# Half of the feed-forward's up-product for both token tiles at once, in fp32r with high and low parts

## Chip, cores and metric

The kernel runs on the 8 cores of one Trainium2 chip. Each core computes one batch row by itself; no core sends to another. The metric is the device time of the slowest core in microseconds, and a version's time is the median of its runs.

## What is computed

One decoder layer with norms behind each block, in fp32, on 256 tokens of 256 features per core:

```python
x = _layernorm(x + attention(x))               # 16 heads of 16, 4 key heads, rotary, causal
x = _layernorm(x + cross_attention(x, ctx))    # 64 context tokens, masked; delta normed by itself
# feed-forward
routing_weights, _ = top_k(x @ gate_w, 2)
h = square(relu(x @ up_w))                     # 256 -> 1024
y = h @ down_w + (x @ expert_weight) * routing_weights.sum(-1)
x = _layernorm(x + layernorm(y, gamma, beta))
```

## The kernel before

Tokens are two tiles of 128 (`t` = 0, 1), features are `C` = 2 chunks of 128. Every engine (TensorE, ScalarE, VectorE, GpSimd, SyncE) has its own instruction list, written out by hand in order, and semaphores tie them: `._wait_ge(sem, n)` holds an instruction, and all behind it on its engine, until the count is there. All input comes by DMAs issued by SyncE at the start; `wup` (1 MB, the up weights) and `wdn` are the last ones, and no transfer of input is left after about 24 us.

Three stages follow each other: attention, cross-attention, feed-forward. Tile 0 goes ahead of tile 1, and their steps alternate in each engine's list.

Steps by name, in the order in which they are used. `scores_for_max`, `turn_q_max`, `scores`, `exps`, `row_max`: attention scores in two passes. `sums`, `values`, `project_out`, `stats("r1")`, `first_norm`, `turn_x1`, `keep_features(x1T, ..)`: attention's result, its norm, and its transpose, which ScalarE copies from a bank. `project_xq`, `cross_scores`, `cross_exps`, `clip`, `cross_sums`, `cross_values`, `bias_xout`, `project_xout`: cross-attention. `stats("delta")`, `delta_scaled`, `second_residual`, `stats("r2")`, `spread`, `inverse_variance`, `root("r2")` and `second_norm`: VectorE's two norms in a row (with one power on GpSimd and, for tile 1, one square root on ScalarE) which give `x2`. `turn_x2(t)` transposes it on TensorE, `keep_features(x2T, ..)` copies it to SBUF.

The feed-forward (lines 685 to 733): `ffn_up(t, quarter)`, L703, makes hidden units 256 at a time with fp32 matmuls, stationary 128 units of `wup`, moving 128 tokens of `x2T`. A tile has four quarters; two fill the bank `tile_a[t]`, two the bank `tile_b[t]`. `relu(t, half)` (ScalarE) and `square_units` (VectorE) give `h`; `square_high` (ScalarE) and `square_low_p` or `square_low_v` (GpSimd for tile 0, VectorE for tile 1) split it in `h_hi` and `h_lo`, both fp32r. `ffn_down_hi` and `ffn_down_lo` multiply by `wdn_hi` and `wdn_lo` with fp32r matmuls of 256 columns (L716, L730). `expert(t)`, L691, is the expert and gate product with the same kind of parts, from `x2T_hi` and `x2T_lo`, which `x2_high(t)` (ScalarE, a copy) and `x2_low(t)` (VectorE, L1205, a subtraction of two SBUF tensors) make. The parts of the weights are made once: `expert_high`, `down_high(pair)` on ScalarE (L857 is the line of its `copy`), `expert_low(c)`, `down_low(j)` on GpSimd (L349 is the line of its subtraction). `top_two`, `route_weight`, `third_sum` and two more norms end the layer. `keep_warm(n)` issues n small matmuls of no use (L428), so that TensorE isn't idle.

The order around the up-product on TensorE:

```python
cross_sums(1); cross_values(1); turn_x2(0); project_xout(1, 0); project_xout(1, 1)
ffn_up(0, 0); ffn_up(0, 1); ffn_up(0, 2); ffn_up(0, 3)
turn_x2(1); ffn_down_hi(0, 0)
ffn_up(1, 0); ffn_up(1, 1); ffn_up(1, 2); ffn_up(1, 3)
ffn_down_lo(0, 0); ffn_down_hi(0, 1); expert(0); ...
```

## Time and profile before

| | us |
|---|---|
| median of 3 runs (69.57 to 69.76) | 69.72 |
| the profiled execution | 70.18 |
| its span on core 0, the slowest (others 67.5 to 68.3) | 68.5 |
| TensorE busy, matmul | 59.6 (87%) |
| VectorE busy | 47.8 (70%) |
| ScalarE busy | 34.4 (50%) |
| GpSimd busy | 30.4 (44%) |

The median is over separate executions. The profiled execution is one of its own; its span runs from the first to the last instruction, and about 1.7 us lie around it. In the profile's rows PE is TensorE, PEld its weight loads, ACT ScalarE, DVE VectorE, POOL GpSimd. Matmuls are pipelined: a matmul's record is longer than the step to the next one, so the step between starts tells what a matmul costs in a row of them. An fp32 matmul leaves two records.

### The profile page before, as it was taken

The page shows a single profiled execution, that of the slowest core. Times are in us where ns is not written, and L with a number is a line of the kernel's source. Part 1 is how long each engine was busy: PE and PEld are TensorE (multiplying, and loading weights), DVE is VectorE, ACT ScalarE, POOL GpSimd, SP SyncE. Part 2 cuts the span into 40 slices and gives each one's busy share as a digit, 9 for nine tenths or more (in the row PEclk, how much of TensorE's full clock was granted, in tenths as well). Part 3 has the DMA queues.
Part 4 walks back from the last instruction along what each step waited for, and adds up shares of the span by engine and source line. Part 5 has one row for each costly group of instructions (what it writes and reads, how often), then busy time and mean ns, then how long its engine had stood idle before and what let it go on. Part 6 is the DMA issues. An engine that isn't in the chain of part 4 may idle for free.

```text
span 68.5 us, 1581 instructions; the slowest of 8 cores (67.5 to 68.5 us)
## 1 busy us (share of the span) xinstructions
PE 59.6 (87%) x565; PEld 48.8 (71%) x565; DVE 47.8 (70%) x140; ACT 34.4 (50%) x82; POOL 30.4 (44%) x58
## 2 busy tenths in 40 slices
PE   1999999999998999998998988989999999995000
PEld 1999999798764547545567856969998999993000
DVE  3770667799999047377798677783888729988840
ACT  0600286949589999995170034219359456220010
POOL 5910343000049995969204540397339991033200
PEclk9999999999999999999999999999999999999955
DMA  0779999999995100000000000000000000000012
GB/s 0 205 220 192 267 263 291 316 314 324 334 344 220 43 5 0 0 10 0 0 0 0 14 0 0 0 0 10 0 0 0 0 0 0 0 0 0 0 66 87
DMA packets 1593, 6.04 MB, mean 88 GB/s; under 512 B 177, under 2 KB 690, under 8 KB 1330
## 3 DMA queue, kind: packets, MB, share of 16 engines
q1 hardware_dynamic: 1584, 5.94, 28.7%
q8 instruction: 4, 0.07, 0.4%
q14 instruction: 3, 0.02, 0.1%
q10 hardware_dynamic: 2, 0.00, 0.0%
HBM read 5.68 MB, written 0.26 MB: 87 GB/s over the span
## 4 chain that ended last, share of the span: by engine, by line
PE 57%; ACT 17%; DVE 15%; issue 4%; POOLq 1%; POOL 1%; DVEq 0%
PE bank_warm L428 7%; ACT probs L916 6%; PE tile_a L703 6%; PE tile_b L703 5%; PE tile_b L594 3%; ACT wdn_hi L857 3%; PE tile_a L528 3%; DVE bn L1109 2%; PE bank_s L551 2%; PE tile_a L455 2%; PE tile_b L528 2%; PE bank_s L455 2%; ACT k_bd L904 2%; PE bank_s L647 2%; DVE sx L1158 2%
## 5 line engine op out<-in xcount | busy, mean ns | idle before, releaser
L338 POOL TENSOR_SCALAR_AFFINE_SELECT probs<-probs 128x512 f32<-128x512 f32 x8 | 5.0, 634 | 9.5 <-ACT probs L916 9.4
L428 PE MATMUL bank_warm<-warm 128*128 128x128 bf16 x55 | 5.3, 273 | 1.4 <-DVE warm L1267 1.4
L349 POOL TENSOR_TENSOR wdn_lo<-wdn,wdn_hi 128x256 fp32r<-128x256 f32 x8 | 6.3, 812 | 0.5 <-ACT wdn_hi L857 0.5
L916 ACT ACTIVATE probs<-bank_s 128x512 f32<-128x512 f32 x10 | 5.7, 603 | 1.2 <-PE bank_s L551 1.1
L330 POOL TENSOR_TENSOR rstd_r<-mv_r,neghalf 128x1 f32<-128x1 f32 x4 | 2.2, 550 | 8.4 <-DVE mv_r L1120 8.3
L428 PEld LDWEIGHTS bank_warm<-warm 128*128 128x128 bf16 x55 | 4.6, 126 | 1.6 <-DVE warm L1267 1.4
L1162 DVE RECIPROCAL rec<-tile_b 128x128 f32<-128x128 f32 x4 | 3.7, 940 | 2.8 <-PE tile_b L560 2.8
L373 POOL TENSOR_TENSOR x_beta<-x,late 128x256 f32<-128x256 f32 x4 | 2.9, 731 | 3.4 <-DVE x L1128 3.4
L1103 DVE TENSOR_REDUCE q_stk<-tile_a 128x2 fp32r<-128x512 f32 (+1 forms) x6 | 4.1, 689 | 0.4
L319 POOL TENSOR_TENSOR rot_s<-qk,first 128x96 f32<-128x96 f32 (+1 forms) x4 | 1.9, 466 | 5.6 <-ACT qk L857 5.6
L551 PE MATMUL bank_s<-qT,kz 128*128 128x512 f32 x10 | 4.2, 456 | 0.2 <-ACT probs L916 0.2
L1103 DVE TENSOR_REDUCE q_stk<-tile_b 128x2 fp32r<-128x512 f32 (+1 forms) x6 | 4.1, 688 | 0.0
L703 PE MATMUL tile_a<-x2T,wup 128*128 128x128 f32 x32 | 4.0, 278 | 0.0
L703 PEld LDWEIGHTS tile_a<-x2T,wup 128*128 128x128 f32 x32 | 3.8, 192 | 0.2 <-ACT x2T L857 0.2
L703 PE MATMUL tile_b<-x2T,wup 128*128 128x128 f32 x32 | 3.9, 275 | 0.0
L1109 DVE BATCH_NORM_STATS2 bn<-tile_b 128x6 f32<-128x256 f32 x4 | 1.7, 430 | 2.9 <-PE tile_b L594 2.9
L703 PEld LDWEIGHTS tile_b<-x2T,wup 128*128 128x128 f32 x32 | 3.7, 192 | 0.0
L1047 DVE TENSOR_TENSOR rot_c<-qk,first 128x192 f32<-128x192 f32 (+1 forms) x4 | 1.3, 352 | 2.7 <-ACT qk L857 2.7
L560 PE MATMUL tile_b<-probs,ones_pad 128*32 128x256 f32 x48 | 3.2, 385 | 0.0
L560 PE MATMUL tile_a<-probs,v_pad 128*32 128x256 f32 x48 | 3.2, 381 | 0.0
L349 POOL TENSOR_TENSOR h_lo<-probs,h_hi 128x256 fp32r<-128x256 f32 x4 | 2.8, 736 | 0.0
L528 PE MATMUL tile_a<-kz,qT 128*128 128x256 f32 (+1 forms) x8 | 2.8, 386 | 0.0
(200 smaller groups left out, 183.3 us busy)
## 6 DMA issues: line engine op xcount, KB each, us to landing
wup<-up_dram SPq DMA_DIRECT2D x1, 1024.0 KB, 15.9
wdn<-down_dram SPq DMA_DIRECT2D x1, 1024.0 KB, 18.1
late<-late_dram SPq DMA_DIRECT2D x1, 776.0 KB, 14.6
proj<-proj_dram SPq DMA_DIRECT2D x1, 768.0 KB, 11.4
ctx_pack<-ctx_dram SPq DMA_DIRECT2D x1, 643.5 KB, 7.9
early<-early_dram SPq DMA_DIRECT2D x1, 640.5 KB, 9.8
first<-first_dram SPq DMA_DIRECT2D x1, 352.0 KB, 3.4
out_dram<-out_sb SPq DMA_DIRECT2D x2, 128.0 KB, 2.2
```

The source lines that it names most:

```text
L338: pool.affine_select(out=tile, in_=tile, compare_op=ALU.is_ge, fill=0.0, base=0, pattern=[[0, R], [1, P]], channel_multiplier=-1)._wait_ge ...
L349: return pool.tensor_tensor(lo, whole, hi.bitcast(F32), ALU.subtract)
L373: pool.tensor_tensor(dst[:, t, :], src[:, t, :], row(beta), ALU.add)._wait_ge(done, t + 1).then_inc(dst_done, 1)
L428: filler = nc.tensor.matmul(bank_warm[:, 0:P], warm[:, :], warm[:, :], start=True, stop=True)
L528: part = nc.tensor.matmul(blocks[:, 2 * i:2 * i + 2, :], qT[:, gp, t, r * P:(r + 1) * P], kz[:, 2 * gp:2 * gp + 2, 0:keys], start=(i == 0) ...
L551: nc.tensor.matmul(out_bank[:, :], kz[:, g, kt * P:(kt + 1) * P], qT[:, g // 2, t, :], start=True, stop=True)._wait_ge(qmT_kept, 2 * t + g ...
L560: last = nc.tensor.matmul(out_bank[PAIR * g:PAIR * (g + 1), 0:C * P].rearrange("p (c q) -> p c q", q=P), weights(kt, g)[:, DH * (1 - odd): ...
L703: last = nc.tensor.matmul(up_units(t, j, j + 1), wup[:, c, j * P:(j + 1) * P], x2T[:, t, c, :], start=(c == 0), stop=(c == C - 1))
L916: nc.scalar.activation(probs[:, g, t + kt, :], exp_banks[n][:, :], ACT.Exp, scale=SCALE)._wait_ge(st_done, n + 1).then_inc(exp_done, 1)
L1103: nc.vector.tensor_reduce(q_stk[:, t, first:first + heads, AT_MAX], max_banks[n][:, :].rearrange("p (r k) -> p r k", k=keys), AX.X, ALU.ma ...
L1109: sums = nc.vector.bn_stats(bn[:, NORMS.index(name), t, 0:6], rows_of(name, t))
L1162: nc.vector.reciprocal(rec[:, t, c, :], tile_b[t][:, c * P:(c + 1) * P])._wait_ge(sum_done, t + 1).then_inc(rec_done, 1)
```

## The change

Hidden units 512 to 1023 of both tiles are now made together: `ffn_up_both(quarter)` takes 256 columns (both tiles' tokens) for each 128 units, with three fp32r matmuls per chunk (high by high, high by low, low by high) in place of one fp32 matmul per chunk and tile. It writes the two banks `tile_b`, each now holding two unit groups of both tiles. The parts `wup_hi` and `wup_lo` lie in the space of `q_stk`, which is free after attention; `up_high(half)` on ScalarE makes the one, `up_low(half, c)` on GpSimd the other. `relu` now covers the first half alone, and `relu_both(quarter)` a quarter of both tiles.

With it the order of the instructions changes on all four engines, from the first projection on. The diff's core (cut: renamed semaphores, the reorders ahead of cross-attention on TensorE and VectorE but for one example, and the callers whose count changes):

```diff
@@ -134,6 +134,8 @@
             return qk_rot[:, t, columns].rearrange("p (h e) -> p h e", e=DH)
 
         q_stk = sb("q_stk", [P, NT, H, STACK], F32R)
+        wup_hi, wup_lo = [q_stk[:, t, :, :].rearrange("p h s -> p (h s)").rearrange("p (c n) -> p c n", c=C)
+                          for t in range(NT)]
         k_stk = sb("k_stk", [P, NT, G, STACK], F32R)
         v_pad = sb("v_pad", [P, NT, G, 3 * DH])
...
@@ -201,8 +203,10 @@
         exp_before = [None, None, 0, 1, 2, 3, 4, 5, None, None, 6, 7]
         bank_ctx_v, bank_ctx_k = bank_warm[:, 0:D], bank_warm[:, D:D + C * S2]
 
-        def up_units(t, j0, j1):
-            return (tile_a, tile_b)[j0 // 4][t][:, (j0 % 4) * P:(j0 % 4 + j1 - j0) * P]
+        def up_units(t, quarter):
+            if quarter < 2:
+                return tile_a[t][:, 2 * quarter * P:(2 * quarter + 2) * P].rearrange("p (j q) -> p j q", q=P)
+            return tile_b[quarter - 2][:, :].rearrange("p (j t q) -> p j t q", t=NT, q=P)[:, :, t, :]
 
         def rows_of(name, t):
...
@@ -264,14 +271,17 @@
         root_done = {n: sem("root_done_" + n) for n in BY_SQRT}
         recip_var = {n: sb("recip_var_" + n, [P, 1]) for n in BY_SQRT}
 
+        def relu_ready(t, quarter):
+            return (relu_done[t], 1) if quarter < 2 else (relu_both_done, quarter - 1)
+
         def inverse_ready(name, t):
...
@@ -356,15 +366,20 @@
                 left(weg_lo[:, c, :], weg[:, c, :],
                      weg_hi[:, c, :])._wait_ge(weg_hi_done, 1).then_inc(weg_lo_done, 1)
 
+            def up_low(half, c):
+                units = slice(half * D, (half + 1) * D)
+                left(wup_lo[:, c, units], wup[:, c, INTER // 2 + half * D:INTER // 2 + (half + 1) * D],
+                     wup_hi[:, c, units])._wait_ge(wup_hi_done, half + 1).then_inc(wup_lo_done, 1)
+
             def down_low(j):
                 left(wdn_lo[:, j, :], wdn[:, j, :],
                      wdn_hi[:, j, :])._wait_ge(wdn_hi_done, j // 2 + 1).then_inc(wdn_lo_done, 1)
...
             x_plus_bias()
             xbo_low(0)
             causal(6)
             causal(7)
+            inverse_root("r1", 0)
             xbo_low(1)
-            inverse_root("r1", 0)
+            up_low(0, 0)
             down_low(0)
-            down_low(1)
-            down_low(2)
-            down_low(3)
+            up_low(0, 1)
+            expert_low(0)
             inverse_root("r1", 1)
+            expert_low(1)
             plus_beta(x1_beta, x1, "x_beta", 0, x1_done, x1b_done)
             plus_beta(x1_beta, x1, "x_beta", 1, x1_done, x1b_done)
             inverse_root("delta", 0)
             inverse_root("r2", 0)
+            down_low(1)
+            down_low(2)
+            down_low(3)
+            inverse_root("delta", 1)
+            down_low(4)
+            down_low(5)
             plus_beta(x2_beta, x2, "f_beta", 0, x2_done, x2b_done)
-            expert_low(0)
-            down_low(4)
-            expert_low(1)
-            inverse_root("delta", 1)
+            up_low(1, 0)
+            down_low(6)
+            up_low(1, 1)
+            down_low(7)
             plus_beta(x2_beta, x2, "f_beta", 1, x2_done, x2b_done)
-            down_low(5)
-            down_low(6)
-            down_low(7)
             square_low_p(0, 0)
...
@@ -700,11 +719,29 @@
                     pe.wait_ge(up_in, 16)
                 for j in (2 * quarter, 2 * quarter + 1):
                     for c in range(C):
-                        last = nc.tensor.matmul(up_units(t, j, j + 1), wup[:, c, j * P:(j + 1) * P], x2T[:, t, c, :],
-                                                start=(c == 0), stop=(c == C - 1))
+                        last = nc.tensor.matmul(up_units(t, quarter)[:, j % 2, :], wup[:, c, j * P:(j + 1) * P],
+                                                x2T[:, t, c, :], start=(c == 0), stop=(c == C - 1))
                         if j == 2 * quarter and c == 0:
                             last._wait_ge(x2T_kept, t + 1)
-                last.then_inc(up_done, 1)
+                if quarter == 1:
+                    last.then_inc(up_done[t], 1)
+
+            def ffn_up_both(quarter):
+                half = quarter - 2
+                pe.wait_ge(wup_hi_done, half + 1)
+                pe.wait_ge(wup_lo_done, C * (half + 1))
+                if quarter == 2:
+                    pe.wait_ge(x2_hi_done, NT)
+                for i in range(2):
+                    units = slice((2 * half + i) * P, (2 * half + i + 1) * P)
+                    for c in range(C):
+                        for w, feat in ((wup_hi, x2T_hi), (wup_hi, x2T_lo), (wup_lo, x2T_hi)):
+                            last = nc.tensor.matmul(tile_b[half][:, 2 * i * P:2 * (i + 1) * P], w[:, c, units],
+                                                    feat[:, :, c, :], start=(c == 0 and w is wup_hi and feat is x2T_hi),
+                                                    stop=(c == C - 1 and w is wup_lo))
+                            if quarter == 2 and i == 0 and c == 0 and w is wup_hi and feat is x2T_hi:
+                                last._wait_ge(x2_lo_done, NT)
+                last.then_inc(up_both_done, 1)
 
             def ffn_down_hi(t, quarter):
...
@@ -745,14 +782,14 @@
             project_qkv(0, 1)
             bias_rows(1, 1)
             project_qkv(1, 0)
+            turn_q(0, 0)
+            turn_k(0)
             project_qkv(1, 1)
-            turn_k(0)
-            turn_q(0, 0)
-            turn_q(0, 1)
             project_ctx()
             scores_for_max(0)
+            turn_q(0, 1)
+            turn_q(1, 0)
...
@@ -804,8 +841,8 @@
             cross_values(0)
             bias_xout(0)
             keep_warm(5)
+            turn_x1(1)
             project_xout(0, 0)
-            turn_x1(1)
             project_xout(0, 1)
             project_xq(1, 0)
             project_xq(1, 1)
@@ -814,27 +851,25 @@
             cross_scores(1, 2)
             cross_scores(1, 3)
             keep_warm(5)
-            bias_xout(1)
             keep_warm(6)
             keep_warm(8)
             cross_sums(1)
             cross_values(1)
-            turn_x2(0)
+            bias_xout(1)
             project_xout(1, 0)
             project_xout(1, 1)
+            turn_x2(0)
             ffn_up(0, 0)
             ffn_up(0, 1)
-            ffn_up(0, 2)
-            ffn_up(0, 3)
+            expert(0)
             turn_x2(1)
-            ffn_down_hi(0, 0)
             ffn_up(1, 0)
             ffn_up(1, 1)
-            ffn_up(1, 2)
-            ffn_up(1, 3)
+            ffn_up_both(2)
+            ffn_up_both(3)
+            ffn_down_hi(0, 0)
             ffn_down_lo(0, 0)
             ffn_down_hi(0, 1)
-            expert(0)
             ffn_down_hi(0, 2)
             ffn_down_hi(0, 3)
             ffn_down_lo(0, 1)
...
@@ -929,10 +964,19 @@
                                      bank_sx(t, u)[:, 0:C * P], ACT.Exp,
                                      scale=SCALE)._wait_ge(sx_done, 4 * t + u + 1).then_inc(xexp_done, 1)
 
-            def relu(t, half):
-                nc.scalar.activation(relu_u[:, t, 4 * half:4 * half + 4, :].rearrange("p j q -> p (j q)"),
-                                     (tile_a, tile_b)[half][t][:, :],
-                                     ACT.Relu)._wait_ge(up_done, 4 * t + 2 * half + 2).then_inc(relu_done, 1)
+            def relu(t):
+                nc.scalar.activation(relu_u[:, t, 0:4, :].rearrange("p j q -> p (j q)"), tile_a[t][:, :],
+                                     ACT.Relu)._wait_ge(up_done[t], 1).then_inc(relu_done[t], 1)
+
+            def relu_both(quarter):
+                nc.scalar.activation(relu_u[:, :, 2 * quarter:2 * quarter + 2, :].rearrange("p t j q -> p j t q"),
+                                     tile_b[quarter - 2][:, :].rearrange("p (j t q) -> p j t q", t=NT, q=P),
+                                     ACT.Relu)._wait_ge(up_both_done, quarter - 1).then_inc(relu_both_done, 1)
+
+            def up_high(half):
...
@@ -988,22 +1032,21 @@
             exps(3)
             exps(4)
             exps(5)
+            up_high(0)
             keep_q_max(1, 1)
-            keep_ctx_keys()
+            exps(6)
+            up_high(1)
             xbo_high(0)
-            exps(6)
             exps(7)
             exps(8)
             exps(9)
-            xbo_high(1)
+            keep_ctx_keys()
             bo_high()
             exps(10)
             exps(11)
+            xbo_high(1)
             expert_high()
             down_high(0)
-            down_high(1)
-            down_high(2)
-            down_high(3)
             keep_features(x1T, tile_a, 0, x1T_done, x1T_kept)
             keep_xq_a(0)
             cross_exps(0, 0)
@@ -1012,29 +1055,32 @@
             cross_exps(0, 3)
             keep_features(x1T, tile_a, 1, x1T_done, x1T_kept)
             keep_xq_a(1)
+            down_high(1)
             cross_exps(1, 0)
             cross_exps(1, 1)
             cross_exps(1, 2)
             cross_exps(1, 3)
+            prime_root()
             keep_features(x2T, tile_a, 0, x2T_done, x2T_kept)
-            prime_root()
-            relu(0, 0)
+            x2_high(0)
+            down_high(2)
+            down_high(3)
             root("r2")
-            x2_high(0)
+            relu(0)
+            keep_features(x2T, tile_a, 1, x2T_done, x2T_kept)
+            x2_high(1)
+            keep_expert(0)
             square_high(0, 0)
-            keep_features(x2T, tile_a, 1, x2T_done, x2T_kept)
-            relu(0, 1)
-            x2_high(1)
             square_high(0, 1)
+            relu(1)
+            relu_both(2)
             square_high(0, 2)
-            square_high(0, 3)
-            relu(1, 0)
-            relu(1, 1)
+            relu_both(3)
             square_high(1, 0)
             square_high(1, 1)
+            square_high(0, 3)
             square_high(1, 2)
             square_high(1, 3)
-            keep_expert(0)
             keep_expert(1)
             routed_high()
             root("r4")
...
             def square_units(t, quarter):
                 units = slice(2 * quarter, 2 * quarter + 2)
-                nc.vector.tensor_tensor(h[:, t, units, :].rearrange("p j q -> p (j q)"),
-                                        up_units(t, 2 * quarter, 2 * quarter + 2),
-                                        relu_u[:, t, units, :].rearrange("p j q -> p (j q)"),
-                                        ALU.mult)._wait_ge(relu_done, 2 * t + quarter // 2 + 1).then_inc(h_done, 1)
+                nc.vector.tensor_tensor(h[:, t, units, :], up_units(t, quarter), relu_u[:, t, units, :],
+                                        ALU.mult)._wait_ge(*relu_ready(t, quarter)).then_inc(h_done[t], 1)
 
             def square_low_v(t, quarter):
...
             weighted_x(1, 0)
             stats("delta", 0)
             spread("delta", 0)
+            keep_xq_v(1)
             delta_scaled(0)
-            keep_xq_v(1)
             second_residual(0)
-            stats("r2", 0)
             clip(1, 0)
             clip(1, 1)
             clip(1, 2)
+            clip(1, 3)
+            stats("r2", 0)
             spread("r2", 0)
-            clip(1, 3)
-            second_norm(0)
             inverse_xsums(1)
             weighted_x(0, 1)
             weighted_x(1, 1)
+            second_norm(0)
             stats("delta", 1)
             spread("delta", 1)
             delta_scaled(1)
             second_residual(1)
+            x2_low(0)
             stats("r2", 1)
             spread("r2", 1)
             inverse_variance("r2")
             second_norm(1)
             square_units(0, 0)
-            x2_low(0)
+            top_two(0)
             square_units(0, 1)
             x2_low(1)
+            square_units(1, 0)
+            square_units(1, 1)
```

Of the reorders that are not shown, on VectorE `turn_sin(t, part)` goes ahead of `turn_cos`, `scaled_bias`, `scaled_weights` and `bo_low` move to other places, and `first_norm(1)` goes ahead of `weighted_x(0, 0)`.

## Rows read from the trace of the kernel before

**Rows 1.** The page: engines, and tenths of 40 slices (1.71 us each).

```profile
PE 59.6 (87%) x565; PEld 48.8 (71%) x565; DVE 47.8 (70%) x140; ACT 34.4 (50%) x82; POOL 30.4 (44%) x58
...
PE   1999999999998999998998988989999999995000
...
PEclk9999999999999999999999999999999999999955
```

**Rows 2.** Chain of waits, merged, core 0: start us, us, what.

```profile
29.37 2.08 ACT wdn_hi L857 x4
31.45 0.28 ACT x1T L857
...
31.77 0.71 PE tile_b L612 x4
...
39.08 0.22 PE tile_a L433 x2
...
43.33 0.80 PE bank_warm L428 x14
44.13 0.62 PE bank_s L647 x16
...
46.18 1.13 PE tile_b L594 x4
```

**Rows 3.** Timeline, 30 to 44 us, core 0: start us, us, what [idle before].

```profile
30.44 1.07 PE L560 MATMUL tile_b<-probs,ones_pad 128*32 128x256 f32 x16
...
38.24 0.54 DVE L1128 TENSOR_SCALAR x<-tile_b,mv_r,rstd_r 128x256 f32<-128x256 f32 x1
...
42.92 0.41 ACT L928 ACTIVATE sx<-bank_s 128x256 f32<-128x256 f32 x1
...
43.46 0.31 DVE L1158 TENSOR_SCALAR sx<-sx,hi_clip 128x256 f32<-128x256 f32 x1
```

**Rows 4.** Timeline, 47 to 62.6 us, core 0.

```profile
47.35 0.43 DVE L1109 BATCH_NORM_STATS2 bn<-tile_b 128x6 f32<-128x256 f32 x1 [1.03 <-PE tile_b L594]
...
49.20 0.43 DVE L1109 BATCH_NORM_STATS2 bn<-r 128x6 f32<-128x256 f32 x1
...
50.32 0.41 DVE L1128 TENSOR_SCALAR x<-r,mv_r,rstd_r 128x256 f32<-128x256 f32 x1 [0.27 <-ACT rstd_r L863]
...
50.79 0.44 PE L433 MATMUL tile_a<-ident,x 128*128 128x128 f32 x2
...
51.26 0.38 ACT L857 ACTIVATE x2T<-tile_a 128x256 f32<-128x256 f32 x1 [0.36 <-PE tile_a L433]
...
51.70 2.05 PE L703 MATMUL tile_a<-x2T,wup 128*128 128x128 f32 x16
...
55.30 0.48 PE L730 MATMUL bank_warm<-wdn_hi,h_lo 128*128 128x256 f32 x2
...
55.58 0.60 ACT L933 ACTIVATE probs<-tile_b 128x512 f32<-128x512 f32 x1 [1.19 <-PE tile_b L703]
...
62.15 0.40 PE L730 MATMUL bank_kt<-wdn_hi,h_lo 128*128 128x256 f32 x2
```

**Rows 5.** Matmuls: one group by form, and two rows of the timeline.

```profile
L703 PE MATMUL tile_b<-x2T,wup 128*128 128x128 f32 x32 | 3.9, 275 | 0.0
...
56.82 0.29 PE L716 MATMUL bank_warm<-wdn_hi,h_hi 128*128 128x256 f32 x1
...
56.95 0.28 PE L716 MATMUL bank_warm<-wdn_lo,h_hi 128*128 128x256 f32 x1
```

**Rows 6.** Timeline and groups of subtractions: GpSimd and VectorE side by side.

```profile
50.81 0.74 POOL L373 TENSOR_TENSOR x_beta<-x,late 128x256 f32<-128x256 f32 x1 [2.17 <-DVE x L1128]
...
50.98 0.85 DVE L1205 TENSOR_TENSOR x2T_lo<-x2T,x2T_hi 128x256 fp32r<-128x256 f32 x1
...
52.47 0.92 DVE L1205 TENSOR_TENSOR x2T_lo<-x2T,x2T_hi 128x256 fp32r<-128x256 f32 x1 [0.30 <-ACT x2T_hi L857]
...
L1201 DVE TENSOR_TENSOR h_lo<-probs,h_hi 128x256 fp32r<-128x256 f32 x4 | 1.6, 420 | 1.4 <-ACT h_hi L955 1.4
...
29.93 0.48 DVE L1260 TENSOR_SCALAR xwo_rs<-proj,rs 128x512 f32<-128x512 f32 x1
...
L349 POOL TENSOR_TENSOR wdn_lo<-wdn,wdn_hi x8: 726/730/1035, 30.0 to 53.1; 128x256 fp32r<-128x256 f32 x8
```

More of the change, by code:

```diff
@@ L389, in _ @@
             causal(4)
+            keep_v(0)
+            keep_v(1)
             causal(5)
@@ L764, in _ @@
             scores(0)
+            scores_for_max(7)
             turn_q_max(0, 1)
-            scores_for_max(7)
+            scores(1)
             scores_for_max(8)
-            scores(1)
+            scores_for_max(9)
             scores(2)
-            scores_for_max(9)
             turn_q_max(1, 0)
@@ L1290, in _ @@
             dve.wait_ge(qkv_in[0], 16)
+            turn_sin(0, 0)
             turn_cos(0, 0)
-            turn_sin(0, 0)
             turn_add(0, 0)
+            split_lo(0, 0)
+            split_k_lo(0)
             turn_cos(0, 1)
-            split_k_lo(0)
+            turn_cos(1, 0)
             turn_sin(0, 1)
             turn_add(0, 1)
-            split_lo(0, 0)
+            turn_sin(1, 0)
+            turn_add(1, 0)
             split_lo(0, 1)
-            turn_sin(1, 0)
-            turn_cos(1, 0)
+            split_lo(1, 0)
+            turn_sin(1, 1)
             turn_cos(1, 1)
-            turn_add(1, 0)
-            split_k_lo(1)
-            turn_sin(1, 1)
             turn_add(1, 1)
             clip_bounds()
-            split_lo(1, 0)
+            row_max(0)
+            split_k_lo(1)
             split_lo(1, 1)
-            row_max(0)
+            bias_halves()
             row_max(1)
-            scaled_bias()
             row_max(2)
-            bias_halves()
             row_max(3)
@@ L1329, in _ @@
             spread("r1", 0)
+            scaled_weights()
             first_norm(0)
-            scaled_weights()
             keep_ctx_values()
+            bo_low()
             inverse_sums(0, 1)
@@ L1345, in _ @@
             inverse_xsums(0)
+            first_norm(1)
             weighted_x(0, 0)
-            first_norm(1)
             weighted_x(1, 0)
```

58 lines of the change are left out of this document (29 added, 29 removed).

## Prediction, made before the changed kernel was run

> **What bounds the kernel now.** I read the page first. TensorE is busy for 87% of the span at the full granted clock until its work ends [rows 1], so it is the candidate, but a busy share says nothing about a stage. So I read the chain of waits next [rows 2], and then the timeline around each place where the diff moves something [rows 3, 4]. The reader is to see three stretches.
>
> First, from 21.4 to 31.7 us the chain runs through ScalarE: it empties score banks, makes high parts of weights, and only then copies `x1T` of tile 0. Second, from 31.8 to 47.3 it zigzags between TensorE, ScalarE and VectorE through the cross-attention of two tiles. Third, from 47.3 to 62.55 it is TensorE without a gap: up-product of tile 0, `turn_x2(1)`, up-product of tile 1, down-products. Behind it lies a tail of VectorE and GpSimd work (last norms, store), which starts from TensorE's last matmul; the diff leaves it as it is.
>
> The point X matters most: the start of `ffn_up(1, 0)`, at 51.70 [rows 4]. By X the kernel before has already issued all 32 records of tile 0's up-product (16 matmuls, an fp32 matmul has two records) and `ffn_down_hi(0, 0)`. From X it runs dense: 3.60 us of up-product to 55.30, then 7.25 us to the end of the last matmul (62.15 + 0.40) [rows 4]. That is 10.85 us from X to the end.
>
> **The matmuls themselves.** An fp32 matmul of 128 columns issues in 0.225 us: 32 records fill the 3.60 us between 51.70 and 55.30, so 0.1125 a record, two to a matmul [rows 4, 5]. An fp32r matmul of 256 columns issues every 0.12 us (56.82 to 56.95, and 7 of them in 0.84) [rows 5]. The diff takes 16 fp32 matmuls (3.60 us) away and adds 24 fp32r ones (2.88 us). TensorE's own work shrinks by 0.72 us. That is all the arithmetic gives.
>
> **But it is moved behind X.** A matmul over both tiles can't start before `x2T` of tile 1 exists. After the change the work from X on is: `ffn_up(1, 0..1)`, 8 fp32 matmuls, 1.80; `ffn_up_both(2)` and `(3)`, 24 at 0.12, 2.88; then the old rest of 7.25 with `expert(0)` (6 matmuls) gone forward and `ffn_down_hi(0, 0)` (4) come in, 7.25 - 0.24 = 7.01. Sum 11.69 against 10.85: +0.84 us behind X. Ahead of X only 1.80 of up-product, `expert(0)` (0.72) and a turn (0.2) are left in a stretch of 4.4 us, so TensorE idles there. The gain of 0.72 lies in a stretch where TensorE now waits, and the change pays only if X comes at least 0.84 us earlier.
>
> **Where X goes: upstream.** (a) ScalarE. Of four `down_high` (0.52 each) ahead of the `x1T` copy one is left, and two `up_high` of the same 512 elements come in, so 0.52 less [rows 2]. The copy could start at 30.9, but the next user, `project_xq(0, 0)`, is queued behind `sums(1, 0)`, which runs from 30.44 for 1.07 [rows 3]: it starts at 31.50 and not 31.77. Gain 0.27. (b) `first_norm(1)` (38.24 to 38.78) goes ahead of `weighted_x(0, 0)`, and `turn_x1(1)`, at 39.08 in the chain between two halves of `project_xout(0)`, ahead of both [rows 2, 3]: another 0.12, so 0.39. (c) The last clip ends at 43.77, but `cross_sums(1)` starts at 44.06 to 44.13, behind 14 fillers of 0.80 us and `bias_xout(1)` [rows 2, 3]. The last exponential ends at 43.33 (42.92 + 0.41) [rows 3]; 0.39 earlier is 42.94. With the bias moved behind `cross_values(1)` and the clip no longer behind `spread("r2", 0)`, the last clip (0.31) follows at once and `cross_sums(1)` starts at 43.35, against 44.06 to 44.13. So `project_xout(1)` ends near 46.55 instead of 47.31: X gains 0.75.
>
> The early reorders (heads turned before the second projection, `turn_sin` before `turn_cos`) leave the set of TensorE work ahead of the last `scores_for_max` as it was; walking both queues I find each input ready by 0.1 us or more. I take zero, with 0.3 either way. The table load that `prime_root` triggers and the new GpSimd `up_low` work fall into idle time of ScalarE and GpSimd; the second half of `up_low` ends near 53.1 (six GpSimd instructions of 0.73 and some 0.6 of holds from 48.1), ahead of its use at 55. Uncovered, each `up_low` would cost 0.73.
>
> **Where X goes: the norm.** The diff puts `x2_low(0)` between `second_residual(1)` and `stats("r2", 1)`, that is, into VectorE's chain to X (statistics at 47.35 and 49.20, the norm at 50.32, the turn at 50.79, the copy at 51.26, then X) [rows 4]. Its price depends on GpSimd. The same form of subtraction took 0.42 us where GpSimd was idle or almost, but both `x2_low` took 0.85 and 0.92, each started just after a GpSimd instruction, and the GpSimd one that followed took longer too (the group's median is 0.73, its longest 1.035) [rows 6]. After the change ScalarE copies `x2T` of tile 0 when `project_xout(1)` is over (to 47.25), then makes `x2T_hi` (0.4) and `down_high(2)` (0.52): from 48.1 GpSimd has `down_low(4)` and what follows it queued without a pause until 54, and `second_residual(1)` ends at 48.4. So I take the dear price: 0.85 less the 0.05 by which it overlaps its follower, 0.80. The cheap one is 0.37. `second_norm(1)` reads SBUF alone as well. No row shows such an operation held, but `scaled_weights`, such an operation, starts at 29.93 beside the first `wdn_lo` at 30.0, and 1.035 is that one's time, so it does hold GpSimd [rows 6]; the bounds are 0 and one GpSimd instruction, 0.73, and I take 0.20.
>
> The Trainium skill (page "SBUF — State Buffer", section "Who interferes with whom") says that a VectorE operation with two SBUF inputs, or in a two-port mode, and a GpSimd one that reads SBUF exclude each other for a whole instruction. The trace agrees, with the two subtractions of 0.85 and 0.92 beside 0.42 [rows 6]. By the page `second_norm(1)` is held too, up to the full 0.73 that the high bound has, and the sum below would be 1.89; read as if only two-input operations were held, it would be 1.16.
>
> X moves by -0.75 + 0.80 + 0.20 = +0.25 us.
>
> **Behind X.** `top_two(0)` now stands on VectorE ahead of `square_units(0, 1)` and `x2_low(1)`, and waits for `keep_expert(0)`, which ScalarE does after `x2T` and `x2_high(1)`. Copy ends at X - 0.06, two ScalarE operations of 0.4 that overlap by 0.1 reach X + 0.7, `top_two` and `square_units` X + 1.2, `x2_low(1)` X + 1.6 free or X + 2.05 held. TensorE has 1.80 to do and then needs it. Stall 0 to 0.3, I take 0.15. What is queued behind it is all of TensorE's rest. Later `square_high(0, 3)` stands behind `relu_both(3)` and two squares: the relu starts 0.28 after the last issue (55.30 to 55.58) [rows 4], the high part is there 1.80 after it, and TensorE wants it after 14 matmuls, 1.68. Stall 0.12, between 0 and 0.3.
>
> **Sum.** +0.84 + 0.25 + 0.15 + 0.12 = +1.36 us. The profiled execution took 70.18 us (span 68.5), 0.46 above the median of 69.72; I carry the difference to the median: 69.72 + 1.36 = 71.1 us. With all low bounds it is 0.84 - 0.75 + 0.37 = +0.46 (70.2), with all high ones 0.84 - 0.75 + 0.95 + 0.73 + 0.30 + 0.30 = +2.07 (71.8).
>
> **Rivals.** *No hold between VectorE and GpSimd* (chance 0.14): `x2_low(0)` costs 0.37, `second_norm(1)` and the stall behind X nothing. 0.84 - 0.75 + 0.37 + 0.12 = +0.58, 70.3 us. For it: GpSimd's phase may by luck leave gaps. Against: both rows of this very operation.
>
> *The front moves further than I see* (0.20, the case of the other side): the reordered attention brings all of the second tile's chain forward. It decides at one number: what project_xout(1) gains. I have 0.75; at 2.11 it is even with everything else as forecast, at 1.33 where the first rival holds too. In this trace it would have to come from the 9.5 to 31 us stretch, where TensorE and ScalarE alternate as bounds. For it: 9 of the span's 68 us are reordered on all four engines there, and I walked them with durations that hide small bubbles between matmuls. Against: the busy row shows no gap of TensorE up to 21 us [rows 1]. With a gain of 1.7 and no holds: -0.37, 69.35 us. Of its chance 0.07 falls within 0.3%.
>
> *TensorE's clock falls in the new gaps* (0.05): gaps of 0.4 to 0.8 us between 46.8 and X. The row of the granted clock shows full speed through every gap ahead of 62 us and a fall to half only after the last matmul [rows 1]. If `ffn_up(1, 0..1)` ran at the lower of the two levels, its 1.80 us would double on top of the forecast: 71.1 + 1.8 = 72.9 us.
>
> **Numbers.** Forecast 0.61, the rivals 0.14, 0.20, 0.05. About 0.3% (0.2 us) is what a measurement of this kernel can tell from no change. Slower by more: 0.61 + 0.14 + 0.05 = 0.80; within: 0.07; faster: 0.20 - 0.07 = 0.13. The range takes the bounds of the forecast and the first rival and reaches towards the second: 69.7 to 71.8.
>
> **What would show it.** In the profile after: `ffn_up_both` at 0.12 a matmul, 24 of them (step right at 2.9 us in all); `project_xout(1)` ending near 46.6; `x2_low(0)` at 0.8 or more between residual and statistics; X near 51.95; TensorE idle by 1 us or more between 47 and X; a stall ahead of the first `ffn_up_both`; the last matmul near 63.9. I am wrong if X comes before 50.9, if `x2_low(0)` takes 0.4, or if TensorE's rest behind X is shorter than 11.5.

## The result, and the profile after

The change makes the kernel slower. The median is 70.88 us (70.72 to 78.58, 7 runs) against 69.72 (69.39 to 69.82, 7 runs); the ratio is 1.0161, 95% interval 1.0132 to 1.0191, that is 0.92 to 1.33 us. The long runs at the upper end are disturbed ones, with a lowered clock on whole dies, and the ratio leaves them out. The profiled execution took 70.72 us (span 69.1, core 1).

The page after has TensorE busy for less time than before, and at full clock to the end of its work [rows 1]. The digits of its row (second line, 40 slices of 1.73 us) show a hole that was not there: 4 tenths in slice 30, that is 50.1 to 51.8 us, just ahead of X, and 7 in slice 28 (46.6 to 48.4 us):

```profile
PE 59.0 (85%) x557; PEld 47.8 (69%) x557; DVE 48.2 (70%) x140; ACT 35.6 (52%) x84; POOL 33.2 (48%) x62
...
PE   2999999999999999999979978987949999997000
...
PEclk9999999999999999999999999999999999999998
```

The chain of waits after (start us, us, what). Each step answers to one of [rows 2]: `project_xq(0)` starts at 31.48 (31.77), `turn_x1(1)` at 38.15 (39.08), `cross_sums(1)` at 43.05 (44.13) and `project_xout(1)` at 45.17 (46.18), to end at 46.32 instead of 47.31. The new front brings 1.0 us:

```profile
31.48 0.64 PE tile_b L631 x4
...
38.15 0.28 PE tile_a L452 x2
...
43.05 0.69 PE bank_s L666 x16
...
45.17 1.15 PE tile_b L613 x4
```

The timeline after from there. To be seen: the statistics of tile 1's delta at 46.34, where [rows 4] have 47.35; `x2_low(0)` (L1249) at 48.07 beside a GpSimd subtraction that began at 47.99, and 0.95 long; the next statistics at 48.94; the norm at 50.06, the turn at 50.52, the copy at 51.00; X, the start of `ffn_up(1, 0)` (L722), at 51.43 against 51.70. Then `top_two(0)` (L1257) waits 1.18 us for ScalarE, `x2_low(1)` follows it, and `ffn_up_both(2)` (L739) starts at 53.45, though TensorE's own row would reach it at 51.43 + 1.80 = 53.23. The down-product begins at 56.41, has one step of 0.24 (57.94 to 58.18) among its steps of 0.12, and the last matmul ends at 63.06 + 0.40 = 63.46, against 62.55:

```profile
46.34 0.43 DVE L1155 BATCH_NORM_STATS2 bn<-tile_b 128x6 f32<-128x256 f32 x1 [0.62 <-PE tile_b L613]
...
47.67 0.48 DVE L1188 SCALAR_TENSOR_TENSOR r<-delta_g,rstd_delta,x_beta 128x256 f32<-128x256 f32 x1
47.99 1.62 POOL L359 TENSOR_TENSOR wdn_lo<-wdn,wdn_hi 128x256 fp32r<-128x256 f32 x2 [0.35 <-ACT wdn_hi L892]
48.07 0.95 DVE L1249 TENSOR_TENSOR x2T_lo<-x2T,x2T_hi 128x256 fp32r<-128x256 f32 x1
48.94 0.41 DVE L1155 BATCH_NORM_STATS2 bn<-r 128x6 f32<-128x256 f32 x1
...
49.57 0.73 POOL L388 TENSOR_TENSOR x_beta<-x,late 128x256 f32<-128x256 f32 x1
...
50.06 0.41 DVE L1174 TENSOR_SCALAR x<-r,mv_r,rstd_r 128x256 f32<-128x256 f32 x1 [0.27 <-ACT rstd_r L898]
...
50.52 0.44 PE L452 MATMUL tile_a<-ident,x 128*128 128x128 f32 x2 [0.44 <-DVE x L1174]
...
51.00 0.38 ACT L892 ACTIVATE x2T<-tile_a 128x256 f32<-128x256 f32 x1 [0.49 <-PE tile_a L452]
...
51.43 2.05 PE L722 MATMUL tile_a<-x2T,wup 128*128 128x128 f32 x16 [0.47 <-ACT x2T L892]
...
52.14 0.17 DVE L1257 MAX8 top<-moe 128x8 f32<-128x8 f32 x1 [1.18 <-ACT moe L892]
...
52.55 0.84 DVE L1249 TENSOR_TENSOR x2T_lo<-x2T,x2T_hi 128x256 fp32r<-128x256 f32 x1
...
53.45 0.38 PE L739 MATMUL tile_b<-x2T_hi,q_stk 128*128 128x256 f32 x1
...
56.41 0.28 PE L753 MATMUL bank_warm<-wdn_hi,h_hi 128*128 128x256 f32 x1
...
57.94 0.28 PE L753 MATMUL bank_warm<-wdn_lo,h_hi 128*128 128x256 f32 x1
...
58.18 0.38 PE L753 MATMUL bank_warm<-wdn_hi,h_hi 128*128 128x256 f32 x1
...
63.06 0.40 PE L767 MATMUL bank_kt<-wdn_hi,h_lo 128*128 128x256 f32 x2
```

The busy time of the stretch from the end of `project_xout(1)` to X, by windows; the columns are the length, busy us and number of instructions of TensorE, its weight loads, VectorE, ScalarE and GpSimd, then granted clock, DMA share and GB/s. TensorE works for 3.72 of 5.14 us, at the full granted clock of 1.00, that is at the 2.4 GHz level:

```profile
46.29:51.43 5.14, 3.72 (x27) 2.85 (x24) 4.00 (x10) 2.93 (x8) 4.01 (x7) 1.00 0.02 3
```

### The profile page after: what moved, and what is told of

Its sections match the earlier page's. It is cut to its first block, busy times and chain, and to the rows that moved or that the text cites. A ratio compares the mean times of both kernels' runs of the same rounds, so it can differ in the third digit from the quotient of the medians.

```text
span 69.1 us, 1576 instructions; the slowest of 8 cores (68.2 to 69.1 us)
## 1 busy us (share of the span) xinstructions
PE 59.0 (85%) x557; PEld 47.8 (69%) x557; DVE 48.2 (70%) x140; ACT 35.6 (52%) x84; POOL 33.2 (48%) x62
## 2 busy tenths in 40 slices
DMA packets 1593, 6.04 MB, mean 87 GB/s; under 512 B 177, under 2 KB 690, under 8 KB 1330
## 4 chain that ended last, share of the span: by engine, by line
PE 56%; DVE 24%; ACT 6%; issue 5%; POOL 3%; POOLq 1%; DVEq 0%
PE bank_warm L447 5%; PE tile_b L739 4%; PE tile_b L613 4%; PE bank_s L570 4%; DVE sx L1204 3%; DVE bn L1155 3%; PE bank_warm L753 3%; PE tile_a L722 3%; PE tile_b L579 3%; PE tile_a L579 3%; PE bank_kt L515 3%; PE tile_a L474 2%; PE tile_a L547 2%; PE bank_s L666 2%; POOL rstd_r L340 2%
## 5 line engine op out<-in xcount | busy, mean ns | idle before, releaser
L722 PE MATMUL tile_a<-x2T,wup 128*128 128x128 f32 x32 | 4.1, 281 | 0.9 <-ACT x2T L892 0.9
L722 PEld LDWEIGHTS tile_a<-x2T,wup 128*128 128x128 f32 x32 | 3.7, 192 | 1.4 <-ACT x2T L892 1.4
L739 PE MATMUL tile_b<-x2T_hi,q_stk 128*128 128x256 f32 x16 | 3.1, 289 | 0.0
L359 POOL TENSOR_TENSOR q_stk<-wup,q_stk 128x256 fp32r<-128x256 f32 x4 | 3.0, 743 | 0.0
L892 ACT ACTIVATE q_stk<-qk_rot 128x256 fp32r<-128x256 f32 x4 | 1.7, 414 | 2.4 <-DVE qk_rot L1112 2.4
```

The costliest lines, as they stand in the source:

```text
L359: return pool.tensor_tensor(lo, whole, hi.bitcast(F32), ALU.subtract)
L722: last = nc.tensor.matmul(up_units(t, quarter)[:, j % 2, :], wup[:, c, j * P:(j + 1) * P], x2T[:, t, c, :], start=(c == 0), stop=(c == C - 1))
L739: last = nc.tensor.matmul(tile_b[half][:, 2 * i * P:2 * (i + 1) * P], w[:, c, units], feat[:, :, c, :], start=(c == 0 and w is wup_hi and ...
```

## The experiments

All ratios are to the kernel before, measured beside it, with 95% intervals. For orientation: the changed kernel has 1.0161, and 0.001 is 0.07 us.

**Is the saving of the arithmetic real?** `ffn_up_both` with fp32 at the same place:

```diff
-                        for w, feat in ((wup_hi, x2T_hi), (wup_hi, x2T_lo), (wup_lo, x2T_hi)):
-                            last = nc.tensor.matmul(tile_b[half][...], w[:, c, units], feat[:, :, c, :], ...)
+                        last = nc.tensor.matmul(tile_b[half][...], wup[:, c, j * P:(j + 1) * P], x2T[:, :, c, :], ...)
```

> The changed kernel, with the 24 fp32r matmuls of ffn_up_both replaced by 8 fp32 ones of 256 columns on the whole wup and x2T; order, waits and the making of the parts are left as they are. Theory: the arithmetic does save what it should, 3.6 us against 2.96 in the profile after, so this is 0.64 slower than the changed kernel: ratio 1.025 (71.5 us). Rival (the stretch is bound by something else, the relu or the high parts): ratio 1.016 as it was.

Ratio 1.0246 (1.0227 to 1.0265), 71.68 us: 0.0085 or 0.59 us more than the changed kernel. The timeline of TensorE has the 16 records (L739) of the 8 matmuls, 3.72 us from the first start to the last end, and behind them the down-product (L753). From the first of the 16 to the second matmul of the down-product it is 57.16 - 53.49 = 3.67 us; in the changed kernel, with the 24 fp32r matmuls, it is 56.54 - 53.45 = 3.09, 0.58 less. The forecast saving was 0.72, the measured one 0.59. The loss is not in the matmuls.

```profile
53.49 3.72 PE L739 MATMUL tile_b<-x2T,wup 128*128 128x256 f32 x16
56.86 0.47 PE L753 MATMUL bank_warm<-wdn_hi,h_hi 128*128 128x256 f32 x1
57.16 0.28 PE L753 MATMUL bank_warm<-wdn_lo,h_hi 128*128 128x256 f32 x1
```

**Is the work behind X the loss?** Quarter 2 by tile again, in fp32:

```diff
             ffn_up(0, 1)
+            ffn_up_two(0)      # quarter 2 of tile 0, fp32, in tile_b[0]
             expert(0)
             turn_x2(1)
             ffn_up(1, 0)
             ffn_up(1, 1)
-            ffn_up_both(2)
+            ffn_up_two(1)      # quarter 2 of tile 1, fp32
             ffn_up_both(3)
```

> The changed kernel, with quarter 2 of the up-product again in fp32 by tile, tile 0's part ahead of turn_x2(1), where TensorE idles, tile 1's behind X, and quarter 3 for both at once in fp32r as the change has it. TensorE's work is 0.36 more in all. Theory (the loss is work behind X): behind X 0.90 stands in place of 1.44, and the stall of 0.22 for x2_low(1) is covered: 0.76 less, ratio 1.005 (70.1 us). Rival (total work counts): 0.36 more, ratio 1.021.

Ratio 1.0049 (1.0032 to 1.0066), 70.14 us: 0.78 us less than the changed kernel, though TensorE does more. The timeline, for X, the start of `ffn_up_two(1)` and the last matmuls, has X at 51.63 (this core began its feed-forward 0.2 later, 47.18), `ffn_up_two(1)` starts 1.89 behind it instead of 2.02, and from X to the last matmul's end it is 11.25 us, where the changed kernel has 63.46 - 51.43 = 12.03. The rival, by which total work counts, is out.

```profile
51.63 2.05 PE L722 MATMUL tile_a<-x2T,wup 128*128 128x128 f32 x16 [0.47 <-ACT x2T L900]
...
53.52 1.06 PE L732 MATMUL tile_b<-x2T,wup 128*128 128x128 f32 x8
...
62.48 0.40 PE L774 MATMUL bank_kt<-wdn_hi,h_lo 128*128 128x256 f32 x2
```

**What does x2_low(0) cost in the chain, and why?** First in the changed kernel, with GpSimd sent behind it:

```diff
             inverse_root("delta", 1)
+            pool.wait_ge(x2_lo_done, 1)
             down_low(4)
```

> The changed kernel, with GpSimd's down_low(4) waiting for x2_low(0). Theory (hold): x2_low(0) took 0.95 us there because GpSimd subtractions ran beside it; alone it takes 0.42, so X (the start of ffn_up(1, 0)) comes some 0.45 earlier, GpSimd is some 0.3 later and that is hidden. Ratio to the kernel before 1.010 (70.4 us). Rival (the subtraction is slow by itself at this place): x2_low(0) stays at 0.9, ratio 1.016 or a little more.

Ratio 1.0112 (1.0085 to 1.0138), 70.68 us. The subtraction (L1250) took 0.42 instead of 0.95, as the theory has it. But X came at 51.18, 0.25 earlier and not the 0.45 that I had expected: GpSimd's two subtractions from 48.64 put the second one beside `second_norm(1)` (L1175), which took 0.68 instead of 0.41. The hold moved to the next operation; half of the gain was lost to it.

```profile
48.08 0.42 DVE L1250 TENSOR_TENSOR x2T_lo<-x2T,x2T_hi 128x256 fp32r<-128x256 f32 x1
...
48.64 1.43 POOL L359 TENSOR_TENSOR wdn_lo<-wdn,wdn_hi 128x256 fp32r<-128x256 f32 x2 [1.00 <-DVE x2T_lo L1250]
...
49.53 0.68 DVE L1175 TENSOR_SCALAR x<-r,mv_r,rstd_r 128x256 f32<-128x256 f32 x1 [0.27 <-ACT rstd_r L899]
...
51.18 2.05 PE L723 MATMUL tile_a<-x2T,wup 128*128 128x128 f32 x16 [0.47 <-ACT x2T L893]
```

Then the same in the kernel before, where GpSimd is idle at this place, and once more with GpSimd busy:

```diff
             second_residual(1)
+            x2_low(0)                      # and x2_high(0) ahead of relu(0, 0) on ScalarE
             stats("r2", 1)
...
+            down_low(5)                    # second run only: GpSimd does not wait for x2(1) first
+            down_low(6)
+            down_low(7)
             plus_beta(x2_beta, x2, "f_beta", 1, x2_done, x2b_done)
-            down_low(5)
-            down_low(6)
-            down_low(7)
```

> The kernel before, with x2_low(0) between second_residual(1) and stats(r2, 1), where the change has it (and x2_high(0) ahead of relu(0, 0)). GpSimd is idle there in this kernel. Theory (hold): x2_low(0) takes 0.42, X and the end come 0.37 later: ratio 1.005 (70.1 us). Rival (slow by itself): 0.85, ratio 1.012.

> The kernel before with x2_low(0) early, as in the run of that name, and now GpSimd's down_low(5) to (7) moved ahead of its wait for x2(1), so that it is busy while x2_low(0), the statistics and second_norm(1) run. No work is added. Theory (hold): x2_low(0) takes 0.8 to 0.95 instead of 0.42, second_norm(1) up to 0.7 more than its 0.41; the end comes 0.5 to 1.2 later than in the run without GpSimd beside it: ratio 1.007 to 1.018, I take 1.012. Rival (no hold, the price was the place): ratio 1.002 as measured without.

Ratios 1.0022 (0.9999 to 1.0044) and 1.0151 (1.0123 to 1.0178): 70.08 and 70.88 us. The first is a miss on the size: I had expected 1.005, with X 0.37 us later. In its trace the statistics start 0.74 us behind the start of `second_residual(1)` (48.28 to 49.01), where the kernel before has 0.52 (48.68 to 49.20), so that a free `x2_low(0)` costs the chain 0.22. The two kernels of this pair hold the same instructions; only GpSimd's order differs, and it is worth 0.9 us. In the timeline of the first, `x2_low(0)` takes 0.42:

```profile
48.68 0.42 DVE L1205 TENSOR_TENSOR x2T_lo<-x2T,x2T_hi 128x256 fp32r<-128x256 f32 x1
```

In the second, GpSimd's three subtractions start at 48.52, and now both `second_residual(1)` (L1142) and `x2_low(0)` (L1205) take 0.94 and 0.95 instead of 0.48 and 0.42. The statistics, with one input, keep their 0.41. I had not expected the residual to be caught too; what I had expected, a held `second_norm(1)`, did not occur here, since GpSimd's three were over. Timeline of the second:

```profile
48.52 2.46 POOL L349 TENSOR_TENSOR wdn_lo<-wdn,wdn_hi 128x256 fp32r<-128x256 f32 x3
48.59 0.94 DVE L1142 SCALAR_TENSOR_TENSOR r<-delta_g,rstd_delta,x_beta 128x256 f32<-128x256 f32 x1
...
49.45 0.95 DVE L1205 TENSOR_TENSOR x2T_lo<-x2T,x2T_hi 128x256 fp32r<-128x256 f32 x1
50.32 0.41 DVE L1109 BATCH_NORM_STATS2 bn<-r 128x6 f32<-128x256 f32 x1
```

**What is the new front worth without the new feed-forward?** The kernel before with the change's order of attention and cross-attention on all engines (the diff is that of the change, less its feed-forward):

> The kernel before, with the change's reorders of attention and cross-attention (and prime_root, down_high, expert_low at their new places), and its feed-forward in the old order with fp32 by tile. Theory: the new front is worth 1.0 us at the end of project_xout(1) (46.3 instead of 47.3); the feed-forward starts at 47.0 as before since turn_x2(0) now stands behind project_xout(1), and runs dense from there, so about 0.4 comes through: ratio 0.994 (69.3 us). Rival (the reorders are what made the change slow): ratio 1.01 or above.

Ratio 1.0030 (1.0011 to 1.0049), 70.20 us: a miss. The front did come 1.0 us earlier (from `sums(1, 0)` to the statistics of tile 1's delta), but nothing came through. Two reasons stand in its timeline. The feed-forward starts at 47.08, for `turn_x2(0)` stands behind `project_xout(1)` now and its copy takes time; TensorE's 3.60 us of up-product of tile 0 and what follows then reach X no sooner than before. And `second_norm(1)` (L1128) took 0.95: it began at 49.86, and the next GpSimd subtraction at 49.92.

```profile
47.08 2.05 PE L703 MATMUL tile_a<-x2T,wup 128*128 128x128 f32 x16 [0.47 <-ACT x2T L857]
...
49.24 0.73 POOL L373 TENSOR_TENSOR x_beta<-x,late 128x256 f32<-128x256 f32 x1
...
49.86 0.95 DVE L1128 TENSOR_SCALAR x<-r,mv_r,rstd_r 128x256 f32<-128x256 f32 x1 [0.27 <-ACT rstd_r L863]
49.92 1.48 POOL L349 TENSOR_TENSOR wdn_lo<-wdn,wdn_hi 128x256 fp32r<-128x256 f32 x2
...
51.78 0.49 PE L703 MATMUL tile_a<-x2T,wup 128*128 128x128 f32 x2
```

To part the two, GpSimd was kept idle until `x2(1)`:

```diff
             inverse_root("delta", 1)
+            pool.wait_ge(x2_done, NT)
             down_low(4)
```

> The kernel before with the new front, and GpSimd's down_low(4) waiting for x2(1), so that nothing holds second_norm(1), which took 0.95 us in the run of the new front instead of 0.41. Theory: it takes 0.41 again, x2(1) is there near 50.3, TensorE's own row from 47.08 is the bound and X comes at 51.6 or a bit before: 0.2 to 0.4 faster than the new front alone, ratio 0.999. Rival (TensorE's row from turn_x2(0) was the bound in that run too): ratio 1.003 as it was.

Ratio 1.0091 (1.0069 to 1.0113), 70.49 us: a miss on the total, right on the mechanism ahead of X. The norm took 0.41 at 49.45, and X was at 51.66, that is 4.53 behind the feed-forward's start (47.13) instead of 4.70 (47.08 to 51.78): the held norm had cost 0.17 of its 0.54, and the rest was bound by TensorE's own work. But GpSimd's work, pushed behind X, now ran beside VectorE's subtractions of tile 1's `h_lo` (L1202): two of them took 1.37 us, where two took 0.78 in the kernel before. What stands behind them on VectorE slipped, TensorE waited for `routed_lo` (0.20 us at 62.47), and the last matmul came 0.5 later than in the run of the new front (63.09 against 62.60).

```profile
49.45 0.41 DVE L1129 TENSOR_SCALAR x<-r,mv_r,rstd_r 128x256 f32<-128x256 f32 x1 [0.27 <-ACT rstd_r L864]
...
51.66 2.05 PE L704 MATMUL tile_a<-x2T,wup 128*128 128x128 f32 x16
...
56.55 1.37 DVE L1202 TENSOR_TENSOR h_lo<-probs,h_hi 128x256 fp32r<-128x256 f32 x2 [1.41 <-ACT h_hi L956]
```

**All causes at once, in the mixed version.** `x2_low(0)` between `inverse_variance("r2")` and `second_norm(1)`, `expert(0)` behind `turn_x2(1)`, its followers late, GpSimd idle until `x2(1)`, half of the parts of `wup` gone (the diff is cut: GpSimd's order behind that wait and the places of `keep_expert(0)`, `top_two(0)` and `route_weight(0)` change too):

```diff
             ffn_up_two(0)
-            expert(0)
             turn_x2(1)
+            expert(0)
...
+            pool.wait_ge(x2_done, NT)
...
             inverse_variance("r2")
+            x2_low(0)
             second_norm(1)
```

> The mixed version, with every cause found so far taken away: x2_low(0) in the gap in which VectorE waits for the root, GpSimd idle until x2(1) is there, expert(0) behind turn_x2(1) where it fills the copy's latency, its followers late, the unneeded half of the parts of wup gone. Theory: x2(1) near 50.1, X near 51.0, then 1.80 + 0.90 + 1.44 + 7.0: the last matmul ends near 62.15, 0.4 before the kernel before: ratio 0.994 (69.3 us). Rival (some stall that I don't see replaces them): ratio 1.0 or above.

Ratio 1.0166 (1.0143 to 1.0189), 70.99 us: a clear miss. X did come earlier (51.24, and this core began its feed-forward at 47.23), and the down-product began at 55.35. Everything was lost behind it, 12.31 us from X to the end of the last matmul against 11.25 in the mixed run: GpSimd's delayed work held VectorE's subtractions (two `h_lo`, L1251, in 1.85 us), the chain to `routed_lo` slipped, and TensorE waited 0.58 us for it.

```profile
51.24 1.95 PE L721 MATMUL tile_a<-x2T,wup 128*128 128x128 f32 x16
...
56.56 1.85 DVE L1251 TENSOR_TENSOR h_lo<-probs,h_hi 128x256 fp32r<-128x256 f32 x2
...
62.92 0.39 PE L767 MATMUL bank_kt<-routed_lo,ident_r 128*128 128x256 f32 x1 [0.58 <-DVE routed_lo L1279]
```

**Two versions faster than both, by less than 1%.** The first moves one step of the kernel before:

```diff
             keep_warm(5)
-            bias_xout(1)
             keep_warm(6)
             keep_warm(8)
             cross_sums(1)
             cross_values(1)
             turn_x2(0)
+            bias_xout(1)
             project_xout(1, 0)
```

> The kernel before with one step moved on TensorE: bias_xout(1) from the fillers ahead of cross_sums(1) to the place behind turn_x2(0). Theory: cross_sums(1) waited 0.3 us for the fillers behind the last clip; it now starts at the clip, project_xout(1) and ffn_up(0, 0) come 0.2 earlier and TensorE runs dense from there: ratio 0.997 (69.5 us). Rival (VectorE's second_norm(0) takes the gap): ratio 1.000.

Ratio 0.9963 (0.9936 to 0.9990), 69.62 us, as expected: `cross_sums(1)` (L647) at 43.84 and the feed-forward (L703) at 46.92.

```profile
43.84 0.65 PE L647 MATMUL bank_s<-sx,ones_bd 128*32 128x128 f32 x16 [0.36 <-DVE sx L1158]
...
46.92 1.95 PE L703 MATMUL tile_a<-x2T,wup 128*128 128x128 f32 x16
```

The second is the new front with the old feed-forward, arranged so that the feed-forward starts earlier and GpSimd is idle in VectorE's chain without being late behind it:

```diff
             inverse_xsums(1)
+            second_norm(0)
             weighted_x(0, 1)
             weighted_x(1, 1)
-            second_norm(0)
...
             bias_xout(1)
+            turn_x2(0)
             project_xout(1, 0)
             project_xout(1, 1)
-            turn_x2(0)
...
+            down_low(1)
             inverse_root("delta", 0)
             inverse_root("r2", 0)
-            down_low(1)
             down_low(2)
             down_low(3)
-            inverse_root("delta", 1)
             down_low(4)
-            down_low(5)
             plus_beta(x2_beta, x2, "f_beta", 0, x2_done, x2b_done)
+            inverse_root("delta", 1)
+            plus_beta(x2_beta, x2, "f_beta", 1, x2_done, x2b_done)
+            down_low(5)
             down_low(6)
             down_low(7)
-            plus_beta(x2_beta, x2, "f_beta", 1, x2_done, x2b_done)
```

The lines are against the run of the new front; `down_high(1)` and `(2)` on ScalarE, which move forward too, are cut.

> The kernel before with the new front and its old feed-forward, and what the run of the new front lacked: turn_x2(0) ahead of project_xout(1) again (second_norm(0) ahead of the two weighted_x), down_high(1) and (2) and down_low(1) to (4) done in earlier gaps, and GpSimd idle from the delta root to x2(1), with only three down_low behind it as in the kernel before. Theory: the new front is worth something only where the feed-forward starts earlier with it: ffn_up(0, 0) at 46.7 instead of 47.1, TensorE dense from there, second_norm(1) at 0.41: ratio 0.994 (69.3 us). Rival (the front's gain is lost in any arrangement): ratio 1.000 or above.

Ratio 0.9943 (0.9913 to 0.9973), 69.56 us by its own median; its interval overlaps that of the one-step version, so which of the two is the faster is not settled. The feed-forward starts at 46.24, the norm takes 0.41 (at 49.42), X is at 51.10. Against what I had expected, TensorE was not quite dense up to X: it waited 0.21 us for a part of `h_hi` (50.53).

```profile
46.24 1.95 PE L703 MATMUL tile_a<-x2T,wup 128*128 128x128 f32 x16
...
51.10 1.95 PE L703 MATMUL tile_a<-x2T,wup 128*128 128x128 f32 x16
```

## Why the prediction was right, and where steps of it were not

The direction and the cause are right, and the number lies in the range. Several terms were mis-sized, and one sum, X, came out with the wrong sign.

**Work behind X: +0.84.** Right. Without the stalls the stretch is 12.03 - 0.22 - 0.12 = 11.69 us, the forecast number; `ffn_up_both` took 2.96 instead of 2.88, the rest 0.08 less. That it agrees to the last digit is chance (see the stalls below). The stretch from X to the end of the last matmul is 10.84 or 10.85 us on all eight cores of the profiled execution before, and 11.97 to 12.03 after. The mixed run shows that it is this placing, not the arithmetic, that costs; the fp32 run shows that the arithmetic gained 0.59.

**Upstream: -0.75.** All three places were right, one of them was badly mis-sized, and the sum is 1.01 (47.35 to 46.34). Absolute times differ between the cores of one execution (X lies between 50.98 and 51.85 in the one before); counted from `sums(1, 0)` the sum is 0.98 to 0.99, on every core. (a) ScalarE: 0.35 against 0.27 (31.77 to 31.42 in the timeline). `project_xq(0)` starts right behind `sums(1, 0)`, as forecast, and that one from 30.41 instead of 30.44 [rows 3]: of the 0.18 us by which the last reduction of a query starts earlier (21.58 instead of 21.76) next to nothing is left there, and I had taken zero. The 0.18 itself can't be told from scatter: over the eight cores that reduction starts between 21.04 and 21.90 before, and between 20.61 and 21.58 after. (b) `turn_x1(1)`: 0.37 against 0.12. This is the error. The last copy of projected queries on VectorE (L1196) starts at 40.25 instead of 40.97, 0.72 in all. Before, `project_xq(1)` waited for the copy of `x1T` (39.71) and started at 39.77; now the copy ends at 38.85, long before `project_xout(0)` lets TensorE go at 39.16. I had moved the turn, and not followed the copy behind it. The two last copies, before and after:

```profile
40.97 0.35 DVE L1150 TENSOR_SCALAR qxT<-tile_a,ctx_pack 128x128 f32<-128x128 f32 x1
```

```profile
40.25 0.35 DVE L1196 TENSOR_SCALAR qxT<-tile_a,ctx_pack 128x128 f32<-128x128 f32 x1 [0.23 <-PE tile_a L631]
```

(c) The fillers, the bias and the last clip: the other 0.29 against 0.36.

**`x2_low(0)` in the norm's chain: +0.80.** Right in cause; 0.75 net. From the start of `second_residual(1)` to that of the statistics it is 1.27 us (47.67 to 48.94), and was 0.52 (48.68 to 49.20; the residual's row of the kernel before stands below). Of the 0.75 the subtraction by itself is 0.22, as the run with GpSimd idle shows, and not the cheap 0.37 of the forecast; the other 0.53 is GpSimd's hold. It was shown by 0.42 without GpSimd's work in two kernels and 0.95 with it in two.

```profile
48.68 0.48 DVE L1142 SCALAR_TENSOR_TENSOR r<-delta_g,rstd_delta,x_beta 128x256 f32<-128x256 f32 x1
```

**`second_norm(1)`: +0.20.** This step missed: it cost nothing in the changed kernel (0.41 at 50.06). In other runs the same operation lost 0.27 and 0.54. What decides is the phase, which the section on the hardware tells.

**X: +0.25.** This sum failed: X came 0.27 earlier (-1.01 + 0.75 = -0.26), not 0.25 later. Term (b), off by 0.25, and the norm, by 0.20, make nearly all of the difference. One of the marks that I had named, X near 51.95, is thereby wrong, though not its bound of 50.9.

**Stalls behind X: +0.15 and +0.12.** Measured 0.22 and 0.12 (the high part of quarter 3 lets its first matmul go at 58.18; the one before started at 57.94, so 0.24 for a step of 0.12). Of the 0.22 only 0.13 is waiting for `x2_low(1)`: in the mixed run the next matmul comes 1.89 us behind X, not 1.80, though it needs nothing of VectorE. The other 0.09 belongs to the matmuls, so the 11.69 above is rather 11.78.

The sum of the measured terms, -0.27 + 0.84 + 0.22 + 0.12 = +0.91, is the last matmul's move, 62.55 to 63.46. The forecast of 1.36 was too high by the error in X, and the median moved by 1.16 (by the interval of the ratio, 0.92 to 1.33). The profiled execution itself moved by only 0.54, from 70.18 to 70.72. The rest is in the store of the result: from the last matmul's end to the span's end it is 5.98 us before and 5.59 after, and the page's rows of the two output transfers (KB each, median us from issue to landing) have 2.2 us before and 1.8 after. The cores of one execution differ by as much there (5.58 to 6.04 before), so this is scatter, and it can be part of the 0.46 by which the execution before lay above its median.

```profile
out_dram<-out_sb SPq DMA_DIRECT2D x2, 128.0 KB, 2.2
```

```profile
out_dram<-out_sb SPq DMA_DIRECT2D x2, 128.0 KB, 1.8
```

**The range.** Its upper end was added up wrongly: the high bounds make 0.84 - 0.75 + 0.95 + 0.73 + 0.30 + 0.30 = +2.37 and not +2.07, so it should have been 72.1 instead of 71.8. The result lies inside either way.

**The rivals.** *No hold* is out by the pair of runs above. *The front moves further* had a true core: 1.0 instead of 0.75. It did not reach the 2.11 at which it decides. *The clock falls* is out: 1.00 through a stretch in which TensorE is busy for 3.72 of 5.14 us.

What stays open is what the early reorders are worth, for no run takes them alone. No run takes the new order behind X on ScalarE and VectorE alone either: the two stalls there are read from the timeline.

## What to carry to other kernels

Batching two tiles in one matmul moves the first tile's work behind the arrival of the second; count the work on both sides of that arrival, not in total, before the saving in cycles. Before an operation goes into the chain that sets such an arrival, look at what GpSimd does beside it: the hold can double the time of an operation with two SBUF inputs, and in some phases of one with a single input too, and pushing GpSimd's work away sends the hold to whatever VectorE does later. An upstream gain counts only if every engine's own row can start earlier with it.
